# Expert blocks of 128 slots in pairs of two experts, two row loads a pair, stores issued by ScalarE

## The chip, the cores and the metric

The program runs on one core of a Trainium2 chip. The metric is the device time of one execution in microseconds (us). The kernel before took 4134.79 us, the median of three runs (4131.93, 4134.79 and 4146.66 us). The profiled execution that all rows below come from took 4135.22 us; its span from the first to the last instruction is 4133.4 us.

A core has five engines. TensorE (PE) multiplies and transposes matrices, VectorE (DVE), ScalarE (ACT) and GpSimd (POOL) work on elements, SyncE (SP) does no arithmetic and here issues most DMAs. Each engine has a queue of its own, in which a sequencer takes up the instructions in order. Some instructions, such as loads of a register, register arithmetic and the issue of a DMA, are done by that sequencer itself. The profile names them after the queue: SPq is SyncE's, and what stands as PEldq is TensorE's.

## The reference

The reference adds six sublayers in turn to a stream of 128 sequences of 32 tokens with 128 features. The one that matters here is the third, a mixture of 64 experts of which each of the 4096 tokens uses 8:

```python
def _L0_ffn_ref(hidden_states, gate_w, w_gate, w_up, w_down):
    TOP_K = 8
    x = hidden_states.reshape(-1, D)
    scores = jax.nn.softmax(x @ gate_w.T, axis=-1)
    topk_w, topk_ids = jax.lax.top_k(scores, TOP_K)
    topk_w = topk_w / (topk_w.sum(axis=-1, keepdims=True) + 1e-20)
    flat_ids = topk_ids.reshape(-1)
    sort_idx = jnp.argsort(flat_ids)
    sorted_tokens = x[sort_idx // TOP_K]
    group_sizes = jnp.zeros((E,), jnp.int32).at[flat_ids].add(1)
    g = jax.lax.ragged_dot(sorted_tokens, jnp.swapaxes(w_gate, 1, 2), group_sizes)
    u = jax.lax.ragged_dot(sorted_tokens, jnp.swapaxes(w_up, 1, 2), group_sizes)
    out = jax.lax.ragged_dot(jax.nn.silu(g) * u, jnp.swapaxes(w_down, 1, 2), group_sizes)
    unsorted = jnp.zeros_like(out).at[sort_idx].set(out)
    return (unsorted.reshape(B * S, TOP_K, D) * topk_w[..., None]).sum(axis=1)
```

So there are 4096 x 8 = 32768 rows of 128 values, sorted by expert. Each expert has a hidden width of 96.

## The kernel before

The sublayers run one after the other, with a barrier of all engines between stages. The mixture (`experts_one`, L2323) has three stages.

*Routing* (`route_one`, L2110). PE, ACT and DVE compute the scores, the eight experts of each token and the place of each of its rows. In DRAM there is a buffer `xs` with one region per expert, and GpSimd scatters the normalized rows of `acc` into it by 256 indirect DMAs (L2205). Beside it SyncE writes a block of zeros behind the last row of each region (L2194 and L2195), and DVE computes a table `tab` for the next stage: row 0 is the row of `xs` at which a block begins, row 1 the block's expert.

*The expert loop* (L2364 to L2500). A block is 256 rows of one expert, and every expert's last block is only partly filled. 32768 rows make 128 full blocks, and 64 experts can add 64 partly filled ones, so the loop has a fixed `BLOCKS` = 192 steps, written out without a loop instruction. Step `j` goes through these instructions:

- SP, `load(j)` (L2370): a `value_load` takes the block's row out of `tab` into a register (a TENSOR_LOAD and two register instructions at L2373), two more register instructions and the DMA itself follow at L2374. It brings 256 rows, 128 KB, to one of the eight places (`RING`) of `xg`.
- PE, `turn_x(j)` (L2402): two transposes, which wait for the load. DVE copies the result to `xT` (L2477).
- PE, `up(j)`: a `value_load` takes the expert's number (L2407), a register instruction works out where its weights are (L2412), and two products with 192 columns follow. ACT makes silu of the one half (L2453), DVE multiplies it with the other (L2484).
- PE, `turn_h(j)` (L2422): two transposes; ACT copies the result (L2461).
- PE, `down(j)` (L2431): one register instruction and two products with the same expert's down weights. DVE copies the 256 rows to one of eight places of `yk` (L2492).
- SP, `store(j)` (L2380): a DMA of 128 KB to `ys` in DRAM.

Each engine's order is written out by hand. PE interleaves four blocks: `turn_x(j+3)`, `up(j+2)`, `turn_h(j+1)`, `down(j)`. SP issues eight loads, and from then on one store and one load in turn: `store(j)` waits for `yk` of block `j`, and `load(j+8)` stands behind it. `xT`, `hid`, `hT` and the PSUM tiles have two places each, so an engine can be some steps ahead of another.

*The gather* (L2508 to L2543). GpSimd fetches the eight result rows of each token from `ys` by 256 indirect DMAs (L2515), and DVE adds them up with their weights.

Of the kernel before, what the change touches and what calls it, by code (L numbers as in the profile page):

```python
# [16 lines left out]
P = 128  # L17
B, N, D = 128, 32, 128
# [19 lines left out]
ROWS = ["x_bo", "a_bv", "a_bo", "y_bva", "y_bvt", "y_bo", "y_bf", "b_bv", "b_bo", "m_bv", "m_bo"]  # L38

CONSTS = {"ident": 128, "same8": 128, "head8": 16, "head16": 8, "head8s": 16, "head16q": 4, "quad": 16, "own4": 4, "own4s": 4,  # L40
          "pick": 32, "batch": 4, "iota": 8, "one": 1, "upper": 128, "region": 64, "starts": 16, "blocks": 192}


def const_offset(name):
# [1876 lines left out]
E1, F1, TOP1 = 64, 96, 8  # L1921
# [179 lines left out]
    release(nc, S.values())  # L2101


REGION = B * N + 2 * P
BLOCK = 2 * P
BLOCKS = 192
RING = 8


def route_one(nc, sh, d, xs, idx, idy, w8, tab):  # L2110

    x, acc, ident = sh["x"], sh["acc"], sh["ident"]
    E, GR = E1, TILES // MANY
# [5 lines left out]
    with ExitStack() as ctx:  # L2119
        def sb(name, *shape, dt=FP32, p=P):  # L2120
            return ctx.enter_context(nc.sbuf_tensor(f"f_{name}", [p, *shape], dt))

        BF = mybir.dt.bfloat16
# [6 lines left out]
        same, scaled = sb("same", 2, TOP1, E), sb("scaled", 2, TOP1, E)  # L2130
        grown, carry, carry_bf = sb("grown", E), sb("carry", E), sb("carry_bf", E, dt=BF)
        upper, ones = sb("upper", P, dt=BF), sb("ones", P, dt=BF)
        cnt, cmp, nb, nb_bf = sb("cnt", 1, p=E), sb("cmp", 16, p=E), sb("nb", 1, p=E), sb("nb_bf", P, dt=BF, p=E)
        shift, vals, tops = sb("shift", E), sb("vals", TILES, E), sb("tops", TILES, 8)
        last, ind = sb("last", 1, p=E), sb("ind", BLOCKS, dt=BF, p=E)
        line = sb("line", 4, BLOCKS, p=1)
        tails, zeros = sb("tails", E, dt=mybir.dt.int32, p=1), sb("zeros", 2, D)
        ps = ctx.enter_context(nc.psum_tensor("f_ps", [P, MANY, WIDE], FP32))
        block = ctx.enter_context(nc.Block())
        RK = P + E  # L2140
# [48 lines left out]
        @block.sync  # L2189
        def _(sp):  # L2190
            sp.wait_ge(S["zeros"].sem, S["zeros"].upto(0))
            sp.wait_ge(S["tails"].sem, S["tails"].upto(0))
            for e in range(E):
                at = sp.value_load(tails[0:1, e:e + 1], min_val=e * REGION, max_val=e * REGION + B * N)  # L2194
                sp.dma_start(xs[bass.ds(at, BLOCK), :].rearrange("(c p) d -> p c d", p=P), zeros[:, :, :])\  # L2195
                    .then_inc(zeroed.sem, 16)
            sp.wait_ge(zeroed.sem, zeroed.upto(E - 1))

        @block.gpsimd
        def _(pool):  # L2200
            pool.memset(zeros[:, :, :], 0.0).then_inc(S["zeros"].sem, 1)
            for t in range(TILES):
                pool.wait_ge(S["slots"].sem, S["slots"].upto(t // MANY))
                for k in range(TOP1):
                    pool.indirect_dma_start(out=xs, out_offset=bass.IndirectOffsetOnAxis(ap=idx[:, t, k:k + 1], axis=0),  # L2205
                                            in_=acc[:, t, :], in_offset=None).then_inc(scattered.sem, 16)
            pool.wait_ge(scattered.sem, scattered.upto(TILES * TOP1 - 1))
# [115 lines left out]
def experts_one(nc, sh, d):  # L2323

    with ExitStack() as ctx:  # L2325
# [19 lines left out]
        route_one(nc, sh, d, xs, idx, idy, w8, tab)  # L2345

        S = signals(nc, "fe", "xT_turned xT up_made silu hid h_turned hT down_made y_kept")
        x_in = [Signal(nc.alloc_semaphore(name=f"fe_x_in{s}"), 16) for s in range(RING)]
        y_out = [Signal(nc.alloc_semaphore(name=f"fe_y_out{s}"), 16) for s in range(RING)]
        with ExitStack() as inner:  # L2350
            def sbi(name, *shape):
# [2 lines left out]
            xg, yk = sbi("xg", RING, 2, D), sbi("yk", RING, 2, D)  # L2354
# [7 lines left out]
            AHEAD = RING - 1  # L2362
# [4 lines left out]
            @block.sync  # L2367
            def _(sp):
                def load(j):
                    s = j % RING  # L2370
                    if j >= RING:
                        sp.wait_ge(S["xT_turned"].sem, S["xT_turned"].upto(j - RING))
                    at = sp.value_load(tab[0:1, 0, j:j + 1], min_val=0, max_val=E1 * REGION - BLOCK)  # L2373
                    sp.dma_start(xg[:, s, :, :], xs[bass.ds(at, BLOCK), :].rearrange("(c p) d -> p c d", p=P))\  # L2374
                        .then_inc(x_in[s].sem, 16)

                def store(j):
                    s = j % RING
                    sp.wait_ge(S["y_kept"].sem, S["y_kept"].upto(j))
                    sp.dma_start(ys[j * BLOCK:(j + 1) * BLOCK, :].rearrange("(c p) d -> p c d", p=P), yk[:, s, :, :])\  # L2380
                        .then_inc(y_out[s].sem, 16)

                for j in range(AHEAD):
                    load(j)
                for j in range(BLOCKS):
                    if j + AHEAD < BLOCKS:
                        load(j + AHEAD)
                    store(j)
                for s in range(RING):
                    sp.wait_ge(y_out[s].sem, y_out[s].upto(BLOCKS // RING - 1))  # L2390

            @block.tensor
            def _(pe):
                expert = {}

                def turn_x(j):
                    b, s = j % 2, j % RING
                    pe.wait_ge(x_in[s].sem, x_in[s].upto(j // RING))
                    if j >= 2:
                        pe.wait_ge(S["xT"].sem, S["xT"].upto(j - 2))  # L2400
                    for c in range(2):
                        mm = pe.transpose(ps_x[:, b, c * P:(c + 1) * P], xg[:, s, c, :], ident)  # L2402
                    mm.then_inc(S["xT_turned"].sem, 1)

                def up(j):
                    b = j % 2
                    expert[j] = pe.value_load(tab[0:1, 1, j:j + 1], min_val=0, max_val=E1 - 1)  # L2407
                    pe.wait_ge(S["xT"].sem, S["xT"].upto(j))
                    if j >= 2:
                        pe.wait_ge(S["hid"].sem, S["hid"].upto(j - 2))  # L2410
                    for c in range(2):
                        mm = pe.matmul(ps_u[:, b, c * 2 * F1:(c + 1) * 2 * F1], xT[:, b, c * P:(c + 1) * P],  # L2412
                                       weights[:, bass.ds(expert[j], 1), 0:2 * F1], start=True, stop=True)
                    mm.then_inc(S["up_made"].sem, 1)

                def turn_h(j):
                    b = j % 2
                    pe.wait_ge(S["hid"].sem, S["hid"].upto(j))
                    if j >= 2:
                        pe.wait_ge(S["hT"].sem, S["hT"].upto(j - 2))  # L2420
                    for c in range(2):
                        mm = pe.transpose(ps_h[0:F1, b, c * P:(c + 1) * P], hid[:, b, c, :], ident)  # L2422
                    mm.then_inc(S["h_turned"].sem, 1)

                def down(j):
                    b = j % 2
                    pe.wait_ge(S["hT"].sem, S["hT"].upto(j))
                    if j >= 2:
                        pe.wait_ge(S["y_kept"].sem, S["y_kept"].upto(j - 2))
                    for c in range(2):  # L2430
                        mm = pe.matmul(ps_y[:, b, c * D:(c + 1) * D], hT[0:F1, b, c * P:(c + 1) * P],  # L2431
                                       weights[0:F1, bass.ds(expert[j], 1), 2 * F1:2 * F1 + D], start=True, stop=True)
                    mm.then_inc(S["down_made"].sem, 1)

                pe.wait_ge(held.sem, held.upto(0))
                for j in range(-3, BLOCKS):
                    if j + 3 < BLOCKS:
                        turn_x(j + 3)
                    if 0 <= j + 2 < BLOCKS:
                        up(j + 2)  # L2440
                    if 0 <= j + 1 < BLOCKS:
                        turn_h(j + 1)
                    if j >= 0:
                        down(j)

            @block.scalar
            def _(act):
# [15 lines left out]
                for j in range(-2, BLOCKS):  # L2463
                    if j + 2 < BLOCKS:
                        silu(j + 2)
                    if 0 <= j + 1 < BLOCKS:
                        keep_hT(j + 1)
                act.preload_act_table_set("natural_log_exp_and_others")

            @block.vector  # L2470
            def _(dve):
# [22 lines left out]
                for j in range(-3, BLOCKS):  # L2494
                    if j + 3 < BLOCKS:
                        keep_xT(j + 3)
                    if 0 <= j + 2 < BLOCKS:
                        hidden(j + 2)
                    if j >= 0:
                        keep_y(j)  # L2500
# [259 lines left out]
def _constants():  # L2760
# [16 lines left out]
        "starts": np.tile(np.arange(16) * BLOCK, (P, 1)),  # L2777
# [74 lines left out]
```

## Time and profile before

| | |
|---|---|
| time of the profiled execution | 4135.22 us |
| its span | 4133.4 us |
| scatter of the rows by GpSimd | 1134 to 1473 us |
| expert loop: first load issued to last store issued | 1478.6 to 1818.9 us |
| first indirect DMA of the gather | 1822.4 us |
| loads and stores of the loop | 192 and 192, of 128 KB each |

All times in the rows below are in us from the start of the span, unless ns is written. PE is the matmul side of TensorE and PEld its loading of weights; both overlap, so their busy times don't add up. PEclk is the mean clock that TensorE was granted, as a share of 2.4 GHz; its two levels are 1.0 (2.4 GHz) and 0.5 (1.2 GHz). In a timeline, the bracket behind a row says how long the engine had been idle before and who ended that.

### The profile page before, as it was taken

What the parts mean: (1) busy time and instruction counts of PE and PEld (TensorE: products, weight loads), DVE (VectorE), ACT (ScalarE), POOL (GpSimd) and SP (SyncE); (2) the same over time, 40 slices, a digit from 0 to 9 for tenths busy, and PEclk for the clock granted to TensorE, in tenths of its full rate; (3) what the DMA queues carried; (4) which work ended last, traced back from release to release, by engine and by line L of the source; (5) the groups of instructions that cost most, each with busy time, mean ns of one, the idle gap of its engine ahead of it and who ended that gap; (6) DMA issues with size and microseconds to landing.
All of it is one profiled execution on the core that took longest, in us unless ns stands there. A gap on an engine that the chain in (4) does not pass through costs nothing. (4 is left out here: it accounts for less than half of the span.)

```text
span 4133.4 us, 90442 instructions
## 1 busy us (share of the span) xinstructions
PE 3131.0 (76%) x30574; PEld 2540.3 (61%) x30574; DVE 2211.6 (54%) x5834; ACT 1626.0 (39%) x4545; POOL 1441.2 (35%) x2558
## 2 busy tenths in 40 slices
PE   7999999987610069950009999999997777749998
PEld 5666666666510058850008888888886666549998
DVE  5776777765583036643336666666665556661111
ACT  4666666655400023320003333333344556524443
POOL 1222222222177710027765555555553222240000
PEclk9999999999855589985559999999998989959999
DMA  2000000000213135532210000000000000000000
GB/s 78 16 20 20 20 20 15 20 7 1 90 63 116 64 110 152 151 112 53 53 52 17 16 20 15 18 17 15 20 15 1 1 1 1 1 11 11 10 10 20
DMA packets 158236, 150.44 MB, mean 36 GB/s; under 512 B 18680, under 2 KB 137728, under 8 KB 157696
## 3 DMA queue, kind: packets, MB, share of 16 engines
q1 hardware_dynamic: 141696, 114.86, 9.2%
q0 software_dynamic: 16384, 33.59, 2.8%
q8 instruction: 87, 1.43, 0.1%
q14 instruction: 69, 0.57, 0.0%
HBM read 95.95 MB, written 52.43 MB: 36 GB/s over the span
## 5 line engine op out<-in xcount | busy, mean ns | idle before, releaser
L2515 POOL DMA_INDIRECT f_yg<-f_ys,f_idy x256 | 241.6, 944 | 427.3 <-PEq L2325 349.6
L1519 ACT ACTIVATE y_prob<-y_ps_s,y_mx 128x514 f32<-128x514 f32 x256 | 176.5, 689 | 378.9 <-DVE y_mx L1702 378.9
L2205 POOL DMA_INDIRECT f_xs<-acc,f_idx x256 | 255.2, 997 | 102.4 <-issue 83.4
L1332 PEld LDWEIGHTS y_ps_o<-y_v,y_pT 128*128 128x128 f32 x2048 | 248.8, 191 | 58.8 <-issue 42.0
L1332 PE MATMUL y_ps_o<-y_v,y_pT 128*128 128x64 f32 x2048 | 272.0, 276 | 10.1 <-DVE y_om L1773 8.8
L77 POOL TENSOR_TENSOR x_px<-x_prob,consts 128x64 f32<-128x64 f32 x256 | 75.5, 295 | 560.7 <-ACT x_prob L856 560.7
L2653 ACT ACTIVATE g_hid<-g_ps_h,g_b 128x512 f32<-128x512 f32 x256 | 176.1, 688 | 240.4 <-PE g_ps_h L100 237.8
L856 ACT ACTIVATE x_prob<-x_ps_s,x_mx 128x289 f32<-128x289 f32 x512 | 250.8, 496 | 45.9 <-DVE x_mx L1017 42.3
L1375 PE MATMUL y_ps_y<-consts,y_xn 128*128 128x128 f32 x32 | 9.1, 283 | 339.0 <-DVE y_xn L1734 339.0
L2669 DVE SCALAR_TENSOR_TENSOR x<-g_ps_y,g_w_now,x 128x128 f32<-128x128 f32 x256 | 72.1, 345 | 345.4 <-PE g_ps_y L2619 345.4
L1024 DVE COPY x_pT<-x_ps_t 128x512 f32<-128x512 f32 x256 | 177.1, 692 | 143.8 <-PE x_ps_t L644 139.9
L2619 PEld LDWEIGHTS g_ps_y<-g_w,g_hid 128*128 128x128 f32 x2048 | 237.8, 192 | 5.2
L2619 PE MATMUL g_ps_y<-g_w,g_hid 128*128 128x128 f32 x2048 | 238.2, 275 | 0.0
L2402 PE MATMUL fe_ps_x<-consts,fe_xg 128*128 128x128 f32 x384 | 75.9, 279 | 207.8 <-DMA fe_xg<-f_xs 207.5
L1527 ACT ACTIVATE y_pT<-y_ps_t 128x512 f32<-128x512 f32 x256 | 153.1, 598 | 192.7 <-PE y_ps_t L1318 192.6
L1375 PEld LDWEIGHTS y_ps_y<-consts,y_xn 128*128 128x128 f32 x32 | 4.6, 144 | 339.2 <-DVE y_xn L1734 339.2
L1702 DVE TENSOR_REDUCE y_mx<-y_ps_s 128x1 f32<-128x514 f32 x256 | 176.6, 690 | 66.8 <-PE y_ps_s L1304 62.6
L630 PE MATMUL x_ps_s<-x_kT,x_wide 32*128 32x289 f32 x1024 | 195.3, 458 | 3.1 <-issue 3.1
L1017 DVE TENSOR_REDUCE x_mx<-x_ps_s 128x2 f32<-128x578 f32 x256 | 193.1, 754 | 8.0 <-PE x_ps_s L630 3.8
L2477 DVE COPY fe_xT<-fe_ps_x 128x256 f32<-128x256 f32 x192 | 79.9, 416 | 197.4 <-PE fe_ps_x L2402 196.9
L2402 PEld LDWEIGHTS fe_ps_x<-consts,fe_xg 128*128 128x128 f32 x384 | 48.9, 145 | 211.0 <-issue 203.4
L2412 PE MATMUL fe_ps_u<-f_weights,fe_xT 128*128 x768 | 168.2, 342 | 12.3 <-DVE fe_xT L2477 7.3
(442 smaller groups left out, 9052.6 us busy)
## 6 DMA issues: line engine op xcount, KB each, us to landing
fe_xg<-f_xs SPq DMA_DIRECT2D x192, 128.0 KB, 2.2
f_ys<-fe_yk SPq DMA_DIRECT2D x192, 128.0 KB, 2.1
x_ctxT<-ctx_dram SPq DMA_DIRECT2D x32, 514.0 KB, 3.5
y_ctxT<-ctx_dram SPq DMA_DIRECT2D x32, 514.0 KB, 3.5
f_weights<-w_one_dram SPq DMA_DIRECT2D x1, 10240.0 KB, 27.8
f_xs<-f_zeros SPq DMA_DIRECT2D x64, 128.0 KB, 1.8
f_xs<-acc,f_idx POOLq DMA_INDIRECT x256, 2.2
f_yg<-f_ys,f_idy POOLq DMA_INDIRECT x256, 2.5
```

The lines of the kernel that those rows point to most:

```text
L630: mm = pe.matmul(ps_s[:, gg, 0:KEYS], wide[mine, s, b, :, :], kT[mine, b % 2, :], start=True, stop=True)
L856: ins = act.activation(prob[:, p, g, :], ps_s[:, gg, 0:KEYS], ACT.Exp, bias=mx[:, p, g:g + 1], accum_out=den[:, s, b, gg:gg + 1])
L1017: dve.tensor_reduce(mx[:, p, :], ps_s[:, 2 * p:2 * p + 2, 0:KEYS], AX.X, ALU.max, negate=True)\
L1024: dve.tensor_copy(pT[:, u % 2, :, :, :], ps_t[:, :].rearrange("p (g c n) -> p g c n", g=2, c=MC))\
L1332: mm = pe.matmul(ps_o[:, b, at:at + GW], pT[:, u % 2, g, c, :], v[:, b % 2, c, g * D + at:g * D + at + GW], start=(u == 0 and g == 0 and c ...
L1519: ins = act.activation(prob[:, p, :, :], ps_s[:, 2 * p:2 * p + 2, 0:M], ACT.Exp, bias=mx[:, p:p + 1], accum_out=den[:, s, b, p:p + 1])
L1702: dve.tensor_reduce(mx[:, p:p + 1], ps_s[:, 2 * p:2 * p + 2, 0:M], AX.XY, ALU.max, negate=True)\
L2205: pool.indirect_dma_start(out=xs, out_offset=bass.IndirectOffsetOnAxis(ap=idx[:, t, k:k + 1], axis=0), in_=acc[:, t, :], in_offset=None).t ...
L2412: mm = pe.matmul(ps_u[:, b, c * 2 * F1:(c + 1) * 2 * F1], xT[:, b, c * P:(c + 1) * P], weights[:, bass.ds(expert[j], 1), 0:2 * F1], start= ...
L2515: pool.indirect_dma_start(out=yg[:, s, k * D:(k + 1) * D], out_offset=None, in_=ys, in_offset=bass.IndirectOffsetOnAxis(ap=idy[:, t, k:k + ...
L2619: mm = pe.matmul(ps_y[:, n % 2, j * D:(j + 1) * D], hid[:, n % 2, k, j * P:(j + 1) * P], w2[:, s, k, :], start=(k == 0), stop=(k == K - 1))
L2653: act.activation(hid[:, n % 2, k, :], ps_h[:, k, :], ACT.Relu, bias=b1[:, s, k:k + 1])\
```

## The change

Blocks have 128 rows of one expert, and a step works on a pair of two neighbouring blocks, which may belong to two experts. 256 full blocks and 64 partly filled ones make 320, so the loop has 160 steps for 192. Each half of a step has its own row in `xs` and its own expert: SP does two `value_load`s and two DMAs of 64 KB, PE does two `value_load`s and works out the place of the weights for each half. The two halves count on one semaphore of 32. The stores leave SP's queue: ACT issues `store(j-1)` behind `keep_hT(j+1)`, as one DMA of 128 KB as before. With that ACT's queue also holds the final wait for all stores, ahead of the table load that ends the block. SP no longer waits for results; a load waits only for the transposes that free its place in the ring. The regions of `xs` and the blocks of zeros become smaller, the tables longer.

```diff
-REGION = B * N + 2 * P
-BLOCK = 2 * P
-BLOCKS = 192
+REGION = B * N + P
+BLOCK = P
+BLOCKS = 320
+PAIRS = BLOCKS // 2
+STARTS = B * N // BLOCK
...
-                sp.dma_start(xs[bass.ds(at, BLOCK), :].rearrange("(c p) d -> p c d", p=P), zeros[:, :, :])\
+                sp.dma_start(xs[bass.ds(at, BLOCK), :], zeros[:, :])\
                     .then_inc(zeroed.sem, 16)
...
-        x_in = [Signal(nc.alloc_semaphore(name=f"fe_x_in{s}"), 16) for s in range(RING)]
+        x_in = [Signal(nc.alloc_semaphore(name=f"fe_x_in{s}"), 32) for s in range(RING)]
...
-                    at = sp.value_load(tab[0:1, 0, j:j + 1], min_val=0, max_val=E1 * REGION - BLOCK)
-                    sp.dma_start(xg[:, s, :, :], xs[bass.ds(at, BLOCK), :].rearrange("(c p) d -> p c d", p=P))\
-                        .then_inc(x_in[s].sem, 16)
-
-                def store(j):
-                    s = j % RING
-                    sp.wait_ge(S["y_kept"].sem, S["y_kept"].upto(j))
-                    sp.dma_start(ys[j * BLOCK:(j + 1) * BLOCK, :].rearrange("(c p) d -> p c d", p=P), yk[:, s, :, :])\
-                        .then_inc(y_out[s].sem, 16)
-
-                for j in range(AHEAD):
+                    for c in range(2):
+                        at = sp.value_load(tab[0:1, 0, 2 * j + c:2 * j + c + 1], min_val=0,
+                                           max_val=E1 * REGION - BLOCK)
+                        sp.dma_start(xg[:, s, c, :], xs[bass.ds(at, BLOCK), :]).then_inc(x_in[s].sem, 16)
+
+                for j in range(PAIRS):
                     load(j)
-                for j in range(BLOCKS):
-                    if j + AHEAD < BLOCKS:
-                        load(j + AHEAD)
-                    store(j)
-                for s in range(RING):
-                    sp.wait_ge(y_out[s].sem, y_out[s].upto(BLOCKS // RING - 1))
...
-                    expert[j] = pe.value_load(tab[0:1, 1, j:j + 1], min_val=0, max_val=E1 - 1)
+                    expert[j] = [pe.value_load(tab[0:1, 1, 2 * j + c:2 * j + c + 1], min_val=0, max_val=E1 - 1)
+                                 for c in range(2)]
...
                         mm = pe.matmul(ps_u[:, b, c * 2 * F1:(c + 1) * 2 * F1], xT[:, b, c * P:(c + 1) * P],
-                                       weights[:, bass.ds(expert[j], 1), 0:2 * F1], start=True, stop=True)
+                                       weights[:, bass.ds(expert[j][c], 1), 0:2 * F1], start=True, stop=True)
...
-                                       weights[0:F1, bass.ds(expert[j], 1), 2 * F1:2 * F1 + D], start=True, stop=True)
+                                       weights[0:F1, bass.ds(expert[j][c], 1), 2 * F1:2 * F1 + D], start=True, stop=True)
...
+                def store(j):
+                    s = j % RING
+                    act.wait_ge(S["y_kept"].sem, S["y_kept"].upto(j))
+                    act.dma_start(ys[j * 2 * BLOCK:(j + 1) * 2 * BLOCK, :].rearrange("(c p) d -> p c d", p=P),
+                                  yk[:, s, :, :]).then_inc(y_out[s].sem, 16)
+
+                for j in range(-2, PAIRS):
+                    if j + 2 < PAIRS:
                         silu(j + 2)
-                    if 0 <= j + 1 < BLOCKS:
+                    if 0 <= j + 1 < PAIRS:
                         keep_hT(j + 1)
+                    if j >= 1:
+                        store(j - 1)
+                store(PAIRS - 1)
+                for s in range(RING):
+                    act.wait_ge(y_out[s].sem, y_out[s].upto(PAIRS // RING - 1))
                 act.preload_act_table_set("natural_log_exp_and_others")
```

In the middle of the loop, SP's queue before is a load and a store in turn (ISA rows are register instructions; `f_tab` is `tab`, `fe_xg` the rows of a block, `fe_yk` its results):

```order
L2374 DMA fe_xg<-f_xs 128x2x128
L2380 DMA f_ys<-fe_yk 128x2x128
L2373 TENSOR_LOAD f_tab
L2373 ISA x2
L2374 ISA
```

SP's queue now, one load of 128 rows, of which a step has two:

```order
L2375 TENSOR_LOAD f_tab
L2375 ISA x2
L2377 ISA
L2377 DMA fe_xg<-f_xs 128x128
L2375 TENSOR_LOAD f_tab
```

The stores are gone from it, and the four instructions of a load stand twice in each step.

TensorE's queue before, one step from the transposes of the rows to the next ones:

```order
L2402 MATMUL fe_ps_x<-consts,fe_xg 128x128 x2
L2407 TENSOR_LOAD f_tab
L2407 ISA x2
L2412 ISA
L2412 MATMUL fe_ps_u<-f_weights,fe_xT 128x192 x2
L2422 MATMUL fe_ps_h<-consts,fe_hid 96x128 x2
L2431 ISA
L2431 MATMUL fe_ps_y<-f_weights,fe_hT 128x128 x2
```

The same step of TensorE's queue now:

```order
L2392 MATMUL fe_ps_x<-consts,fe_xg 128x128 x2
L2397 TENSOR_LOAD f_tab
L2397 ISA x2
L2397 TENSOR_LOAD f_tab
L2397 ISA x2
L2403 ISA
L2403 MATMUL fe_ps_u<-f_weights,fe_xT 128x192
L2403 ISA
L2403 MATMUL fe_ps_u<-f_weights,fe_xT 128x192
L2413 MATMUL fe_ps_h<-consts,fe_hid 96x128 x2
L2422 ISA
L2422 MATMUL fe_ps_y<-f_weights,fe_hT 128x128
```

A second register load with its two register instructions stands ahead of the products, and each of the two products of `up` and of `down` has a register instruction of its own. The matmuls of a step are the same in number and size.

## Rows read from the trace of the kernel before

**Rows 1.** Copies of results by DVE, and stores: ns min/median/max, first and last start

```profile
L2492 DVE COPY fe_yk<-fe_ps_y x192: 424/425/427, 1488.3 to 1818.4; 128x256 f32<-128x256 f32 x192
L2380 SPq DMA_DIRECT2D f_ys<-fe_yk x192: 359/470/1758, 1488.8 to 1818.9; - x192
```

**Rows 2.** Busy time by stretch

```profile
core 0: us, PE busy (x) PEld busy (x) DVE busy (x) ACT busy (x) POOL busy (x), PEclk, DMA share, GB/s
930.00:1110.00 180.00, 141.45 (x3106) 118.97 (x3105) 103.11 (x329) 99.78 (x284) 42.08 (x58) 0.91 0.00 1
1487.00:1818.00 331.00, 314.54 (x2285) 292.07 (x2285) 203.12 (x571) 115.26 (x383) 0.00 (x0) 0.99 0.52 150
1619.80:1623.20 3.40, 3.40 (x16) 3.18 (x15) 1.21 (x3) 0.79 (x3) 0.00 (x0) 0.50 0.56 165
```

**Rows 3.** Timeline of PE, two neighbouring steps: start, us, line

```profile
1624.80 0.61 PE L2431 MATMUL fe_ps_y<-f_weights,fe_hT 96*128 x4
...
1626.34 0.61 PE L2431 MATMUL fe_ps_y<-f_weights,fe_hT 96*128 x4
```

**Rows 4.** Timeline of SP's queue, one step of the loop

```profile
1497.03 0.37 SPq L2374 DMA_DIRECT2D fe_xg<-f_xs  x1
1497.44 0.47 SPq L2380 DMA_DIRECT2D f_ys<-fe_yk  x1
1498.66 0.37 SPq L2374 DMA_DIRECT2D fe_xg<-f_xs  x1
```

**Rows 5.** Waits of SP's queue: us in total, times, longest us

```profile
SPq L2380 <- DVE fe_yk L2492: 20.9, 41, 1.4
SPq L2373 <- PE fe_ps_x L2402: 2.9, 11, 0.6
```

**Rows 6.** Timeline of PE after a late load: the next two steps

```profile
1617.99 0.44 PE L2402 MATMUL fe_ps_x<-consts,fe_xg 128*128 128x128 f32 x2 [0.83 <-DMA fe_xg<-f_xs]
...
1619.90 0.64 PE L2422 MATMUL fe_ps_h<-consts,fe_hid 128*96 128x128 f32 x2
...
1622.88 0.55 PE L2422 MATMUL fe_ps_h<-consts,fe_hid 128*96 128x128 f32 x2
```

**Rows 7.** Timeline of SP's queue, three loads with no store between

```profile
1484.75 2.63 SPq L2374 DMA_DIRECT2D fe_xg<-f_xs  x3
```

**Rows 8.** An earlier DMA of one row per partition, issue in ns

```profile
L603 SPq DMA_DIRECT2D x_ctxT<-ctx_dram x32: 328/333/425, 13.5 to 835.6; - x32
```

**Rows 9.** Register loads of SP and PE in the loop, and SP's of the zeros

```profile
L2373 SPq TENSOR_LOAD <-f_tab x192: 262/273/504, 1477.9 to 1809.9; - x192
L2407 PEldq TENSOR_LOAD <-f_tab x192: 295/305/572, 1482.0 to 1814.0; - x192
...
L2194 SPq TENSOR_LOAD <-f_tails x64: 264/398/571, 1275.5 to 1354.3; - x64
```

**Rows 10.** TensorE's queue, 1608.25 to 1609.9 us: starts of one step's queue instructions

```profile
L2400 PEldq EVENT_SEMAPHORE  x2: 51/51/51, 1608.3 to 1609.8; - x2
L2407 PEldq TENSOR_LOAD <-f_tab x1: 301/301/301, 1608.4 to 1608.4; - x1
L2410 PEldq EVENT_SEMAPHORE  x1: 51/51/51, 1609.1 to 1609.1; - x1
L2420 PEldq EVENT_SEMAPHORE  x1: 51/51/51, 1609.3 to 1609.3; - x1
L2429 PEldq EVENT_SEMAPHORE  x1: 51/51/51, 1609.6 to 1609.6; - x1
L2431 PEldq FUSED_REGOPS  x1: 46/46/46, 1609.7 to 1609.7; - x1
```

**Rows 11.** Timeline of the loop's end: ACT, DVE, POOL

```profile
1817.54 1.28 ACT L2468 ACT_TABLE_LOAD   x1
...
1818.40 0.42 DVE L2492 COPY fe_yk<-fe_ps_y 128x256 f32<-128x256 f32 x1 [0.35 <-PE fe_ps_y L2431]
...
1822.42 0.98 POOL L2515 DMA_INDIRECT f_yg<-f_ys,f_idy  x1 [349.56 <-PEq L2325]
```

**Rows 12.** Timeline: table written by DVE, last DMA of the scatter

```profile
1279.60 0.24 DVE L2305 CAST f_tab<-f_line 1x192 int32<-1x192 f32 x1
...
1471.90 0.96 POOL L2205 DMA_INDIRECT f_xs<-acc,f_idx  x1 [0.30 <-issue]
```

More of the change, by code:

```diff
@@ L40 @@
 CONSTS = {"ident": 128, "same8": 128, "head8": 16, "head16": 8, "head8s": 16, "head16q": 4, "quad": 16, "own4": 4, "own4s": 4,
-          "pick": 32, "batch": 4, "iota": 8, "one": 1, "upper": 128, "region": 64, "starts": 16, "blocks": 192}
+          "pick": 32, "batch": 4, "iota": 8, "one": 1, "upper": 128, "region": 64, "starts": 32, "blocks": 320}
 def const_offset(name):
@@ L2132, in route_one @@
         upper, ones = sb("upper", P, dt=BF), sb("ones", P, dt=BF)
-        cnt, cmp, nb, nb_bf = sb("cnt", 1, p=E), sb("cmp", 16, p=E), sb("nb", 1, p=E), sb("nb_bf", P, dt=BF, p=E)
+        cnt, cmp, nb, nb_bf = sb("cnt", 1, p=E), sb("cmp", STARTS, p=E), sb("nb", 1, p=E), sb("nb_bf", P, dt=BF, p=E)
         shift, vals, tops = sb("shift", E), sb("vals", TILES, E), sb("tops", TILES, 8)
@@ L2136, in route_one @@
         line = sb("line", 4, BLOCKS, p=1)
-        tails, zeros = sb("tails", E, dt=mybir.dt.int32, p=1), sb("zeros", 2, D)
+        tails, zeros = sb("tails", E, dt=mybir.dt.int32, p=1), sb("zeros", D)
         ps = ctx.enter_context(nc.psum_tensor("f_ps", [P, MANY, WIDE], FP32))
@@ L2200, in _ @@
         def _(pool):
-            pool.memset(zeros[:, :, :], 0.0).then_inc(S["zeros"].sem, 1)
+            pool.memset(zeros[:, :], 0.0).then_inc(S["zeros"].sem, 1)
             for t in range(TILES):
@@ L2361, in experts_one @@
             block = inner.enter_context(nc.Block())
-            AHEAD = RING - 1
             def halves(ps, b, w):
@@ L2431, in down @@
                         mm = pe.matmul(ps_y[:, b, c * D:(c + 1) * D], hT[0:F1, b, c * P:(c + 1) * P],
-                                       weights[0:F1, bass.ds(expert[j], 1), 2 * F1:2 * F1 + D], start=True, stop=True)
+                                       weights[0:F1, bass.ds(expert[j][c], 1), 2 * F1:2 * F1 + D], start=True, stop=True)
                     mm.then_inc(S["down_made"].sem, 1)
                 pe.wait_ge(held.sem, held.upto(0))
-                for j in range(-3, BLOCKS):
-                    if j + 3 < BLOCKS:
+                for j in range(-3, PAIRS):
+                    if j + 3 < PAIRS:
                         turn_x(j + 3)
-                    if 0 <= j + 2 < BLOCKS:
+                    if 0 <= j + 2 < PAIRS:
                         up(j + 2)
-                    if 0 <= j + 1 < BLOCKS:
+                    if 0 <= j + 1 < PAIRS:
                         turn_h(j + 1)
@@ L2461, in keep_hT @@
                     act.activation(hT[0:F1, b, :], ps_h[0:F1, b, 0:2 * P], ACT.Copy).then_inc(S["hT"].sem, 1)
-                for j in range(-2, BLOCKS):
-                    if j + 2 < BLOCKS:
+                def store(j):
[5 more added lines that the diff above has]
+                    if j + 2 < PAIRS:
                         silu(j + 2)
-                    if 0 <= j + 1 < BLOCKS:
+                    if 0 <= j + 1 < PAIRS:
                         keep_hT(j + 1)
+                    if j >= 1:
[3 more added lines that the diff above has]
+                    act.wait_ge(y_out[s].sem, y_out[s].upto(PAIRS // RING - 1))
                 act.preload_act_table_set("natural_log_exp_and_others")
@@ L2492, in keep_y @@
                     dve.tensor_copy(yk[:, s, :, :], halves(ps_y, b, D)).then_inc(S["y_kept"].sem, 1)
-                for j in range(-3, BLOCKS):
-                    if j + 3 < BLOCKS:
+                for j in range(-3, PAIRS):
+                    if j + 3 < PAIRS:
                         keep_xT(j + 3)
-                    if 0 <= j + 2 < BLOCKS:
+                    if 0 <= j + 2 < PAIRS:
                         hidden(j + 2)
@@ L2776, in _constants @@
         "region": np.tile(np.arange(E1) * REGION + 1, (P, 1)),
-        "starts": np.tile(np.arange(16) * BLOCK, (P, 1)),
+        "starts": np.tile(np.arange(STARTS) * BLOCK, (P, 1)),
         "blocks": np.tile(np.arange(BLOCKS), (P, 1)),
```

## The prediction

> **What bounds the kernel now.** I began with the expert loop as a whole. DVE's copies of the results run from 1488.3 to 1818.4 us [rows 1]: 191 steps in 330.1 us, 1.728 us each. No other stage changes, so the question is what makes a step 1.73 us and what will make it then. Busy time by stretch comes next [rows 2]: in the loop PE is busy for 314.5 of 331 us, which looks like a kernel bound by TensorE, and the DMA engines are at 0.52. The timeline of PE contradicts the first reading: undisturbed, a step takes 1626.34 - 1624.80 = 1.54 us [rows 3]. 192 such steps would be 296 us. PE catches up with something slower and then loses its lead again.
>
> That is SP's queue. From one load to the next, with a store between, it takes 1498.66 - 1497.03 = 1.63 us [rows 4], more than PE's 1.54. Of the loop's 331 us SP waited only 20.9 us for results and 2.9 us for a free place in the ring [rows 5]; the rest it spent issuing. A store that takes up to 1.76 us to issue, against a median of 0.47 [rows 1], explains how 1.63 becomes a mean of 1.73. So the loop is bound by the time in which SP issues one load and one store. One late load shows what that does to PE: it starts at 1617.99 after 0.83 us of idleness that the load ended [rows 6].
>
> **The change part by part.** *SP.* The store goes, 0.47 us of issue. A second load comes, with its own register load and register instructions. Three loads without a store between take 2.63 us from the first issue's start to the last one's end [rows 7]; less the last issue (0.37, as in [rows 4]) that is 2.26 us for two, 1.13 us per load. A pair has two: 2.26 us for 1.63. The DMA is half as large. The nearest row for one row per partition is another DMA whose issue takes 333 ns [rows 8] for 0.37; with that, a pair takes 2.18 us. From the other side, SP's register load had a median of 398 ns for the zeros and 273 ns here [rows 9]; with 398, 2.51 us. I take 2.26, from the loop's own loads. A price near half of it has no row, but none excludes it; it is a rival below.
>
> *PE.* The matmuls of a step stay as they are, 1.54 us. But PE's queue must also work through register loads, waits and addresses, and a register load does not run beside the next instruction of its own queue. L2400 is its wait ahead of the transposes, L2410 that of `up`, L2420 of `turn_h` and L2429 of `down`; L2431 is `down`'s address. One step of the queue, from L2400 to L2400, goes from 1608.3 to 1609.8 us: 1.5 us [rows 10]. The stretch from L2420 to L2429 takes 0.3 us, though pushing two products between L2431 and L2400 takes 0.1 and here there are two transposes; so 0.2 us was a wait, and unhindered the queue needs 1.3 us. It is hidden behind the 1.54 us of matmuls, just. The change adds one register load with its two instructions, 1608.4 to 1609.1: 0.7 us, and two instructions for addresses, by the step from L2429 to L2431 0.1 us each. That gives 2.2 us, or 2.4 if the wait stays. I take 2.3 us. The cover of 1.54 us is gone: PE's own queue becomes longer than PE's work, and as long as SP's.
>
> *The step.* The longer of the two queues sets it: 2.3 us. What the long issues cost before, 1.73 - 1.63 = 0.10 us a step, I keep by half, since SP now runs up to eight pairs ahead and waits for no result: 2.35 us. A load that waits for its place in the ring holds back later loads alone.
>
> One rule speaks of the register load. Its median in the loop is 273 ns on SP and 305 on PE [rows 9]. The Trainium skill, "DMA: Bandwidth & Descriptors", section "Latency and other measured facts", gives a floor of about 600 ns for one. The 384 loads here lie under it, so the measurement decides; by the page's figure PE's queue would need about 0.6 us more in a step, an estimate.
>
> *ACT.* It issues the stores: 0.47 us beside 115.3 / 331 x 1.73 = 0.60 us of work in a step [rows 1, 2]. 1.07 us of 2.35 hides in ACT's idle time. The store of pair j-1 waits for DVE's copy, and `silu(j+2)` stands behind it, then DVE's product and PE's `turn_h`. That copy comes a step before ACT gets there, so I count nothing; a long issue of 1.76 us would hold the next silu for 1.3 us, less than the slack of a step that PE's queue leaves.
>
> *Start and end.* The first transpose now needs two loads: +1.1 us, first copy at 1489.4. At the end DVE's last copy is at 1818.4 and the gather starts at 1822.4, 4.0 us later [rows 11]. ACT's table load, 1.28 us, ended before the last store landed; now it stands behind the wait for it: 5.3 us.
>
> *What costs nothing.* The zeros and the longer tables: `tab` is done at 1279.6 us, the scatter that the stage ends with runs to 1472.9 [rows 12]. 128 more columns on a few rows of 0.3 us would have to become 190 us to show; without that cover they are about 2 us.
>
> **The sum**, in the profiled execution's time of 4135.2 us, which is 0.4 us from the median of the runs: the gather starts at 1489.4 + 159 x 2.35 + 5.3 = 1868.4 us instead of 1822.4. +46.0 us, 4181 us. In general 4135.2 - 327.7 + 159 x step: 2.06 us a step would change nothing. A change under 0.5%, 20.7 us, counts as none here: that is a step between 1.93 and 2.19 us. With 2.25 to 2.45 us the forecast itself spans 4165 to 4197.
>
> **Rivals.** *TensorE's clock falls in the loop.* After the late load PE was granted 0.50, 1.2 GHz, from 1619.8 to 1623.2 us, and a step took 1622.88 - 1619.90 = 3.0 us [rows 2, 6]. Then PE would have idled about 0.8 us of every step, which makes that likelier. Against it: the idle stretches are short and regular, and the stage from 930 to 1110 us, whose PE is busy for 141 of 180 us, was still granted 0.91 [rows 2]. With 0.91 the clock is low for 18% of the time: 1 / (0.82/2.35 + 0.18/3.0) = 2.45 us, 4196 us; low for half of the time, 2.64 us and 4227. The Trainium skill, "TensorE: Matmul & The Clock Gate", section "HAM oscillation — how this bites in real kernels", says that waits between bursts of matmuls can throttle the clock again and again. By that rule it is this rival; the stage before 1110 us bears it out only in part.
>
> *Register loads get slower* when two queues do twice as many. For it: 398 ns for the zeros, and up to 572 ns on PE [rows 9]. With 0.125 us more on each of two, PE's queue takes 2.6 us: 4221 us. Against it: in the loop both queues load already, at 273 and 305.
>
> *PE's register loads stay hidden*, because its queue gets so far ahead that only SP counts, and SP takes 2.18. For it: 1.5 us of queue is hidden today. Against it: one queue works in series, and 2.2 us do not fit behind 1.54. Time 4154 us: no change by the bound above.
>
> *Faster.* The issue of a DMA goes by its rows, so half a load costs 0.19 us less: 0.94 us, a pair 1.88. And PE's second register load runs in the shadow of the first, so that only the load's 0.3 us is added: 1.3 + 0.3 + 0.2 = 1.8. A step of 1.9 us gives 4110 us. It decides only if both hold, below 1.93. Against it: 0.33 us for a DMA of one row per partition against 0.37 for two [rows 4, 8].
>
> **How the numbers follow.** The forecast 0.64, the clock 0.15, slow register loads 0.06, SP alone 0.10, faster 0.05. Slower by over 0.5% is the first three, 0.85; within 0.5% SP alone, 0.10; faster 0.05. The range reaches down to SP alone, 4154, and up between the two prices of the clock, 4212.
>
> **What would show it.** After the change the loads of a pair stand 2.2 to 2.4 us apart in SP's queue, with no store between; PE has an idle time of some 0.7 us ahead of the first product of `up` in every step, ended by "issue" and not by a load; the copies of results are 2.35 us apart; ACT's share rises by the stores and nobody waits for ACT. If PE's idle time is ended by loads instead, SP is the bound, and the same step has another cause. If neither is late and the copies are under 1.93 us apart, the prices of the register loads were wrong. A granted clock under 0.9 in the loop speaks for the first rival.

## The result and the profile after

The changed kernel takes 4187.3 us (median of 4 runs, 4179.0 to 4189.5) against 4136.8 us for the kernel before (4 runs, 4131.9 to 4146.7). The ratio is 1.0115, with a 95% interval of 1.0092 to 1.0139: slower. The prediction said 4181 us, slower, in a range of 4154 to 4212. The profiled execution after is the fastest of the four, 4179.0 us with a span of 4177.2 us; why the other three lie 8 to 10 us above it was not looked into.

First, as before, the copies of the results and the stores, now of 160 steps (ns min/median/max, first and last start):

```profile
L2494 DVE COPY fe_yk<-fe_ps_y x160: 424/425/426, 1494.8 to 1862.1; 128x256 f32<-128x256 f32 x160
L2457 ACTq DMA_DIRECT2D f_ys<-fe_yk x160: 366/366/416, 1496.5 to 1862.6; - x160
```

159 steps in 367.3 us: 2.310 us each, where [rows 1] gave 1.728. The loop has 32 steps fewer and is longer all the same.

Busy time in the loop:

```profile
core 0: us, PE busy (x) PEld busy (x) DVE busy (x) ACT busy (x) POOL busy (x), PEclk, DMA share, GB/s
1490.00:1860.00 370.00, 286.48 (x1903) 243.51 (x1901) 167.62 (x475) 95.66 (x319) 0.00 (x0) 1.00 0.41 112
```

Every engine has room: PE is busy for 0.77 of the loop ([rows 2]: 0.95), the DMA engines for 0.41. The granted clock is 1.00, so no matmul is slower than before. Who waits, in the same loop:

```profile
ACT fe_act L2444 <- PE fe_ps_u L2403: 281.8, 160, 7.9
DVE fe_hid L2486 <- ACT fe_act L2444: 204.1, 160, 2.5
PEld fe_ps_u L2403 <- issue: 122.0, 160, 1.4
PE fe_ps_u L2403 <- issue: 63.1, 126, 0.6
PE fe_ps_u L2403 <- DVE fe_xT L2479: 20.8, 32, 1.2
PEld fe_ps_x L2392 <- DMA fe_xg<-f_xs: 1.7, 1, 1.7
...
PE fe_ps_u L2403 <- DVE fe_hid L2486: 0.6, 1, 0.6
```

ACT waits for PE, and DVE for ACT behind it, which is normal where PE leads. PE's weight loads wait ahead of the product `up` in all 160 steps, and what ends this wait is "issue": nothing another engine or a DMA does. (For the matmul itself DVE's copy of the transposes came last in 32 of them.) A load of rows ended PE's idleness once, at the start. The timeline of two neighbouring steps:

```profile
1600.81 0.62 PEld L2403 LDWEIGHTS fe_ps_u<-f_weights,fe_xT 128*128 128x128 f32 x4 [0.77 <-issue]
1600.82 0.91 PE L2403 MATMUL fe_ps_u<-f_weights,fe_xT 128*128 x4 [0.54 <-issue]
...
1602.23 0.39 PE L2392 MATMUL fe_ps_x<-consts,fe_xg 128*128 128x128 f32 x2
...
1603.14 0.62 PEld L2403 LDWEIGHTS fe_ps_u<-f_weights,fe_xT 128*128 128x128 f32 x4 [0.77 <-issue]
```

1603.14 - 1600.81 = 2.33 us a step. For 0.77 us of it PE loads no weights, for 0.54 us it does not multiply. In PE's queue this is what stands in that time, from 1600.85 to 1603.2 us:

```profile
L2390 PEldq EVENT_SEMAPHORE  x1: 51/51/51, 1601.5 to 1601.5; - x1
L2397 PEldq TENSOR_LOAD <-f_tab x2: 296/297/298, 1601.6 to 1602.3; - x2
L2397 PEldq FUSED_REGOPS  x2: 151/151/151, 1602.0 to 1602.6; - x2
L2397 PEldq SEQ_ASSERT  x2: 18/18/18, 1602.2 to 1602.9; - x2
L2401 PEldq EVENT_SEMAPHORE  x1: 51/51/51, 1602.9 to 1602.9; - x1
```

The two expert numbers of a pair take from 1601.6 to 1602.9, 1.3 us, 0.65 each: a register load of 0.30, the two instructions that check the range, 0.15 and 0.02, and the gaps around them. They begin while the matmuls that were already handed over still run, and end after PE has run out of them.

SP's queue, in the whole loop:

```profile
L2375 SPq TENSOR_LOAD <-f_tab x320: 262/268/541, 1481.1 to 1850.6; - x160
L2377 SPq DMA_DIRECT2D fe_xg<-f_xs x320: 332/333/1000, 1481.8 to 1851.3; - x160
```

319 distances in 369.5 us are 1.158 us per load, 2.317 us per pair. No wait of SP's for PE is listed in the loop, though the ring would have made SP wait had it been faster. So SP's queue is as long as PE's step, 2.317 and 2.310 us, and neither is late for the other. In the step shown PE's queue is not held up by rows either: its register load starts at 1601.6, 0.1 us behind the wait for rows at L2390. Whether each of the two would hold the step by itself, this trace alone cannot say.

The loop's end:

```profile
1862.11 0.42 DVE L2494 COPY fe_yk<-fe_ps_y 128x256 f32<-128x256 f32 x1 [0.35 <-PE fe_ps_y L2422]
1864.47 1.28 ACT L2470 ACT_TABLE_LOAD   x1 [3.24 <-DMA f_ys<-fe_yk]
1867.33 0.98 POOL L2517 DMA_INDIRECT f_yg<-f_ys,f_idy  x1 [391.30 <-PEq L2327]
```

The table load now stands behind the last stores, and the gather starts 5.2 us after the last copy; in [rows 11] it was 4.0.

The gather starts 1867.33 - 1822.42 = 44.9 us later than before. The loop from first to last copy gives 367.3 - 330.1 = 37.2 of it, the first copy is 6.5 us later, the end 1.2 us longer.

### The profile page after: what moved, and what is told of

It reads as the page before. It is cut to its first block and busy times, and to the rows that moved or that the text cites. A ratio compares the mean times of both kernels' runs of the same rounds, so it can differ in the third digit from the quotient of the medians.

```text
span 4177.2 us, 90601 instructions
## 1 busy us (share of the span) xinstructions
PE 3103.3 (74%) x30190; PEld 2490.9 (60%) x30190; DVE 2176.6 (52%) x5738; ACT 1606.6 (38%) x4481; POOL 1444.7 (35%) x2558
## 5 line engine op out<-in xcount | busy, mean ns | idle before, releaser
L2392 PE MATMUL fe_ps_x<-consts,fe_xg 128*128 128x128 f32 x320 | 62.5, 276 | 205.4 <-DMA fe_xg<-f_xs 205.4
L2403 PE MATMUL fe_ps_u<-f_weights,fe_xT 128*128 x640 | 147.5, 353 | 84.5 <-issue 63.1
L2403 PEld LDWEIGHTS fe_ps_u<-f_weights,fe_xT 128*128 128x128 f32 x640 | 100.6, 190 | 122.0 <-issue 122.0
L2479 DVE COPY fe_xT<-fe_ps_x 128x256 f32<-128x256 f32 x160 | 66.4, 415 | 194.1 <-PE fe_ps_x L2392 194.1
```

## The experiments

My theory: two serial queues of nearly the same length, SP's two loads and PE's two register loads, set the step together, and the stores' move to ACT is a gain that they hide. Rivals: one of the two alone is the bound; or the cost lies in the smaller loads or in the stores on ACT. The first four kernels ran on one chip (kernel before there: 4139.7 us, median of 7), the last four on another (4141.4 us, median of 7).

**PE's second register load taken away.**

```diff
-                    expert[j] = [pe.value_load(tab[0:1, 1, 2 * j + c:2 * j + c + 1], ...) for c in range(2)]
+                    expert[j] = pe.value_load(tab[0:1, 1, 2 * j:2 * j + 1], ...)
... both halves of `up` and `down` then use expert[j]
```

> The changed kernel, but PE loads one expert number per pair and uses it for both halves (the second half gets the wrong expert's weights). This takes a register load and two address instructions, about 0.85 us, out of PE's queue in each of 160 steps. Theory (SP's queue and PE's queue are both about 2.3 us long, each a bound by itself): SP's two loads still take 2.2 to 2.3 us, so the time stays near 4187, at 4172 to 4190, and PE's idle time is now ended by loads instead of by issue. Rival one, PE's queue alone sets the step: the step falls to 1.55 to 1.65 us, 4067 to 4083 us. Rival two, SP alone sets it already: the time is unchanged within 3 us and PE's idle time in the changed kernel only followed SP.

Measured: 4180.3 us, inside the range of the theory; ratio to before 1.0101 (1.0084 to 1.0118), 2.313 us a step. Its copies, and PE's waits from 1495 to 1800 us:

```profile
L2493 DVE COPY fe_yk<-fe_ps_y x160: 423/424/426, 1491.0 to 1858.7; 128x256 f32<-128x256 f32 x160
```

```profile
PEld fe_ps_u L2402 <- issue: 72.2, 117, 1.1
...
PEld fe_ps_x L2392 <- DMA fe_xg<-f_xs: 21.6, 42, 1.9
```

The step is as long as before the edit. Loads now end PE's idleness 42 times, ahead of the transposes, but "issue" still ends it 117 times, where I had expected loads in its place. PE's queue shows why, with SP's waits from 1495 to 1800 us behind it:

```profile
L2390 PEldq EVENT_SEMAPHORE  x1: 51/51/51, 1602.3 to 1602.3; - x1
L2397 PEldq TENSOR_LOAD <-f_tab x1: 303/303/303, 1603.2 to 1603.2; - x1
```

```profile
SPq L2375 <- PE fe_ps_x L2392: 3.5, 14, 0.5
```

The queue comes to its wait for rows at 1602.3 us, and the register load behind it starts 0.9 us later; in the changed kernel it was 0.1. Meanwhile PE still has matmuls that were handed over earlier, so the wait is listed nowhere, and PE runs dry only later, ahead of `up`. Over the 96 steps that begin from 1495 to 1720 us, this distance exceeds the usual 0.126 us by 85.8 us in all; in the changed kernel it was 1.7. So PE's queue now waits for SP, SP waits for almost nothing, and SP alone holds the step at 2.31 us. The rival that PE's register loads alone are the bound falls. And "issue" ahead of `up` does not tell a queue of PE's that is too long from one that a late load held up.

**SP's second load taken away.** One register load and one DMA of 128 KB for a pair; the regions end in 256 rows of zeros again, as before the change.

```diff
-                    for c in range(2):
-                        at = sp.value_load(tab[0:1, 0, 2 * j + c:2 * j + c + 1], ...)
-                        sp.dma_start(xg[:, s, c, :], xs[bass.ds(at, BLOCK), :]).then_inc(x_in[s].sem, 16)
+                    at = sp.value_load(tab[0:1, 0, 2 * j:2 * j + 1], ...)
+                    sp.dma_start(xg[:, s, :, :], xs[bass.ds(at, 2 * BLOCK), :].rearrange("(c p) d -> p c d", p=P))\
+                        .then_inc(x_in[s].sem, 32)
... and the larger regions and blocks of zeros
```

> The changed kernel, but SP brings the 256 rows of a pair with one register load and one DMA of 128 KB, from the first half's place (the second half gets wrong rows; the blocks of zeros are 256 rows again). SP's queue falls from 2.3 to 1.13 us a step. Theory (two bounds of nearly the same length): PE's queue still needs 2.25 to 2.3 us, so 4175 to 4190 us. Rival, SP alone sets the step: 1.55 to 1.65 us, 4067 to 4083 us.

Measured: 4174.8 us, at the lower edge of the 4175 to 4190 expected; ratio 1.0085 (1.0068 to 1.0102), 2.299 us a step. The copies, and a wait of SP's and one of PE's from 1495 to 1800 us:

```profile
L2493 DVE COPY fe_yk<-fe_ps_y x160: 423/425/426, 1489.4 to 1855.0; 128x256 f32<-128x256 f32 x160
```

```profile
SPq L2374 <- PE fe_ps_x L2391: 98.5, 128, 1.1
```

```profile
PEld fe_ps_u L2402 <- issue: 99.4, 131, 0.9
```

Now SP has time to spare, 0.77 us on average in 128 of some 133 steps, and PE's queue alone holds the step at 2.30. The rival that SP alone is the bound falls too.

**Both taken away**, by the two edits above.

> Both edits at once: one load of 128 KB and one expert number per pair, with 160 steps and the stores on ACT (the second halves are wrong in rows and weights). Theory: both queues are short, 1.13 and about 1.4 us, PE's matmuls set the step at 1.54 to 1.62 us: 4062 to 4078 us. If the DMA engines or the stores on ACT were the bound, the step would stay above 2 us and the time above 4130.

Measured: 4064.3 us, as the theory had it; ratio 0.9821 (0.9805 to 0.9837), 1.577 us a step:

```profile
L2492 DVE COPY fe_yk<-fe_ps_y x160: 423/424/426, 1492.2 to 1742.9; 128x256 f32<-128x256 f32 x160
```

```profile
1495.00:1725.00 230.00, 229.53 (x1739) 219.36 (x1738) 153.90 (x435) 86.57 (x290) 0.00 (x0) 1.00 0.61 168
```

Against the changed kernel the one edit gives 1.0115 - 1.0101, about 0.1%, which is within the noise, the other 0.3%, which is hardly clear of it, and both together 2.9%. That is two limits of the same height. PE is busy for 229.5 of 230 us, stores on ACT and all. SP's queue is not at the 1.13 us expected: its loads follow each other at 1.56 us, with a register load of 617 ns in the median, so it only just keeps pace.

**The kernel before with its stores on ACT**, 192 steps.

```diff
-                    store(j)    # SP, behind load(j + AHEAD)
+                    if j >= 1:  # ACT, behind keep_hT(j + 1)
+                        store(j - 1)
```

> The kernel before with one part of the change alone: ACT issues the stores, 192 steps of one expert each. Theory (SP's issue of a load and a store, 1.63 us, was the bound before): SP falls to 1.13 us, PE's matmuls set the step at 1.54 to 1.60 us, 25 to 36 us less over 191 steps, 1.3 us more at the end for ACT's table load: 4102 to 4114 us. Rival, PE was the bound before and SP only kept pace: 4134 to 4140 us.

Measured: 4114.2 us, at the upper edge of the 4102 to 4114 expected; ratio 0.9942 (0.9926 to 0.9959), 1.600 us a step:

```profile
L2491 DVE COPY fe_yk<-fe_ps_y x192: 423/425/426, 1488.4 to 1794.0; 128x256 f32<-128x256 f32 x192
L2454 ACTq DMA_DIRECT2D f_ys<-fe_yk x192: 366/367/1302, 1489.4 to 1794.5; - x192
```

```profile
1495.00:1725.00 230.00, 229.97 (x1715) 217.11 (x1715) 151.10 (x429) 85.81 (x286) 0.00 (x0) 1.00 0.60 166
```

```profile
SPq L2373 <- PE fe_ps_x L2390: 62.3, 131, 0.7
```

SP, which before waited 2.9 us in the whole loop for a free place in the ring [rows 5], now waits 62.3 us of 230 for it, and PE is busy throughout. So SP's issue was the bound before, and the stores' move by itself is worth 0.6%. The kernel before this edit and the changed kernel differ by 32 steps too: 4114.2 here against 4064.3 for the run with one load and one expert number, both with PE full, puts the fewer steps at some 50 us.

**The changed kernel with its stores back on SP.**

```diff
-                    if j >= 1:          # ACT
-                        store(j - 1)
+                    if j + AHEAD < PAIRS:   # SP, AHEAD = RING - 1
+                        load(j + AHEAD)
+                    store(j)
```

> The changed kernel with the stores back in SP's queue, in the order of the kernel before. Theory (SP's queue is a bound by itself): a store adds 0.47 us of issue and 0.04 us around it to SP's 2.3 us, so the step becomes 2.75 to 2.85 us, 70 to 86 us more than the changed kernel: 4257 to 4273 us. Rival, PE's queue alone sets the step and SP has room: below 4200 us. Rival, the stores on ACT cost time in the changed kernel: the time falls below 4187.

Measured: 4246.4 us, below the 4257 to 4273 expected; ratio 1.0253 (1.0236 to 1.027), 2.713 us a step. Its copies and stores:

```profile
L2496 DVE COPY fe_yk<-fe_ps_y x160: 423/425/426, 1494.4 to 1925.7; 128x256 f32<-128x256 f32 x160
L2382 SPq DMA_DIRECT2D f_ys<-fe_yk x160: 359/434/1335, 1498.5 to 1926.1; - x160
```

The step grows by 0.40 us, about the 0.43 us of one store's issue, somewhat less than the 0.47 and 0.04 that I had put in. SP's queue is the bound: from 1500 to 1900 us it waited 0.6 us for results and 0.6 us for a place in the ring. The stores on ACT are not what made the change slow: they save 1.4% of it.

**A third register load on PE**, whose value nothing uses.

```diff
                                  for c in range(2)]
+                    pe.value_load(tab[0:1, 1, 2 * j:2 * j + 1], min_val=0, max_val=E1 - 1)
```

> The changed kernel with a third, unused register load and its two instructions in PE's queue in each step: the suspected cost once more. Theory (PE's queue is serial, 0.64 us per register load with its check): the step goes from 2.31 to 2.89 to 2.95 us, 92 to 102 us more: 4279 to 4289 us. Rival (register loads of one queue overlap, only the 0.3 us of the load itself counts): a step of 2.55 to 2.65 us, 4225 to 4241 us.

Measured: 4308.9 us, above the 4279 to 4289 expected; ratio 1.0406 (1.0388 to 1.0423), 3.092 us a step. Copies, the register loads, and SP's wait from 1500 to 1900 us:

```profile
L2495 DVE COPY fe_yk<-fe_ps_y x160: 423/424/426, 1496.4 to 1988.0; 128x256 f32<-128x256 f32 x160
```

```profile
L2397 PEldq TENSOR_LOAD <-f_tab x320: 294/298/492, 1487.6 to 1981.1; - x160
L2399 PEldq TENSOR_LOAD <-f_tab x160: 296/447/581, 1489.1 to 1981.7; - x160
```

```profile
SPq L2375 <- PE fe_ps_x L2392: 100.4, 117, 1.1
```

+0.78 us, all of it in the step: nothing of a register load is hidden once PE's queue is the longer one. The step is longer than I expected by 0.14 us and more: this load took 447 ns where the two ahead of it took 298. That is about the difference; why the third is slower isn't shown.

**One register load for the two numbers of a pair**, on SP and on PE, without the instructions that check their range (the table is cut to that range where it is made). The matmuls, DMAs and steps are those of the changed kernel.

```diff
-                    expert[j] = [pe.value_load(tab[0:1, 1, 2 * j + c:2 * j + c + 1], ...) for c in range(2)]
+                    _, expert[j] = nc.values_load_multi_w_load_instructions(tab[0:1, 1, 2 * j:2 * j + 2],
+                        engines=[mybir.EngineType.PE], ..., skip_runtime_bounds_check_because=...)
... the same for SP's two row numbers
```

> The changed kernel, but one register load brings the two values of a pair, on SP and on PE, and the two instructions that check the value's range are left out (the table is in range by the way it is made); the output is complete. Theory (the register work of both queues is the whole loss): SP's queue falls to 1.5 to 1.65 us, PE's to about 1.35, and the step is set by PE's matmuls or just by SP, 1.56 to 1.68 us: 4065 to 4086 us. If the second DMA of a pair itself were the cost, SP would stay above 2 us and the time above 4130.

Measured: 4083.2 us, near the upper end of the 4065 to 4086 expected; ratio 0.9864 (0.9848 to 0.988), 1.687 us a step, just above the 1.56 to 1.68 expected.

**One register load for eight numbers**, those of four pairs.

```diff
+                    if j % 4 == 0:
+                        _, found = nc.values_load_multi_w_load_instructions(tab[0:1, 1, 2 * j:2 * j + 8], ...)
+                        for k in range(4):
+                            expert[j + k] = found[2 * k:2 * k + 2]
... the same for SP's row numbers
```

> As the kernel with two values per load, but one register load brings eight values, for four pairs, on SP and on PE. Theory: SP's queue falls to about 1.3 us a step, PE's matmuls alone set it at 1.56 to 1.60 us: 4062 to 4074 us, no slower than with two values per load. Rival (a register load costs by the number of values): the gain over two values per load is nil or negative.

Measured: 4057.0 us, below the 4062 to 4074 expected; ratio 0.9794 (0.9778 to 0.9811), 1.547 us a step, ahead of both kernels. Copies of the two kernels, and busy time of the second:

```profile
L2496 DVE COPY fe_yk<-fe_ps_y x160: 423/425/426, 1493.5 to 1761.7; 128x256 f32<-128x256 f32 x160
```

```profile
L2504 DVE COPY fe_yk<-fe_ps_y x160: 423/425/426, 1491.1 to 1737.1; 128x256 f32<-128x256 f32 x160
```

```profile
1500.00:1700.00 200.00, 199.79 (x1544) 193.50 (x1543) 136.06 (x386) 77.27 (x258) 0.00 (x0) 1.00 0.63 172
```

SP still issues two loads of 64 KB in each step here, so the smaller DMAs are not the cost. The register work is. With it spread over four pairs the step is at PE's undisturbed 1.54 us [rows 3], and the 32 steps saved show: the ratio is 0.9794, where 192 steps with the stores on ACT gave 0.9942. Fewer loads and the missing range checks were changed together in these two runs, so their shares are not told apart.

## Why the prediction was right

**The mechanism.** Right. The step became the length of two serial queues, with PE's idle time ahead of `up`, 0.77 us for weight loads and 0.54 for matmuls, ended by "issue" (forecast: some 0.7). The first three experiments show that either queue alone holds the step there and that shortening only one of them gains next to nothing; the prediction said "as long as SP's", and that it was. Its sign for this, idle time ended by "issue" and not by a load, could not have decided it: where SP alone was the bound, with one expert number per pair, "issue" still ended most of PE's waits. Another sign did not come: ACT's share of busy time fell, from 115.3 / 331 = 0.35 to 95.7 / 370 = 0.26, because the step is longer and the profile does not count the issue of a DMA as busy.

**SP's pair**, 2.26 us, came out at 2.317, inside its bounds. The issue of one load took 333 ns, as in the nearest row for one row per partition [rows 8], and not 0.37. Yet the lower bound of 2.18 isn't reached. A stretch without a long issue shows why:

```profile
1650.53 7.21 SPq L2377 DMA_DIRECT2D fe_xg<-f_xs  x7
```

(7.21 - 0.33) / 6 = 1.147 us per load; less the issue that is 0.81 us of register work, where [rows 7] gave 1.13 - 0.37 = 0.76. Three of the seven register loads in this stretch took some 370 ns instead of 268. A pair is 2.29 us so, and the rest, some 0.02 us, is long issues: the mean issue is 344 ns, with the median at 333.

**PE's queue**, 2.2 to 2.4, chosen 2.3: 2.33 in the step shown. The second register load costs 0.65 us with its instructions; I had read 0.7.

**The step** was forecast as 2.35 and is 2.310. The 0.05 for long issues, half of what they had cost before, was too much: with ACT's stores at no more than 416 ns and SP's loads alone they cost 0.02 on SP and nothing that shows on PE. The 0.10 from which it was halved need not have been long issues alone: SP's waits of 20.9 and 2.9 us [rows 5] are 0.12 us in each of 191 steps, and the changed queue has none. The term was (2.35 - 2.310) x 159 = 6.4 us too large.

**The start** was 5.4 us too small. The first copy is 6.5 us later, not 1.1. Of that 3.2 us came from ahead of the loop: the scatter's last DMA starts at 1475.07 us, in [rows 12] at 1471.90. The scatter's first DMA was already 2.9 us later, at 1137.1 instead of 1134.2, and GpSimd's work near 1005 us, in an earlier sublayer that the change leaves alone, 3.0 us. So nearly all of the 3.2 us is none of the change's doing. 1.0 us is the second load that the first transposes wait for, as forecast. The rest, 2.3 us, I missed. In the timelines of the two kernels, the first transposes; of before:

```profile
1478.63 8.76 SPq L2374 DMA_DIRECT2D fe_xg<-f_xs  x8
...
1480.76 0.66 PE L2402 MATMUL fe_ps_x<-consts,fe_xg 128*128 128x128 f32 x2 [203.02 <-DMA fe_xg<-f_xs]
```

And of after:

```profile
1475.07 0.96 POOL L2207 DMA_INDIRECT f_xs<-acc,f_idx  x1 [0.30 <-issue]
...
1481.81 12.76 SPq L2377 DMA_DIRECT2D fe_xg<-f_xs  x12
...
1484.95 0.66 PE L2392 MATMUL fe_ps_x<-consts,fe_xg 128*128 128x128 f32 x2 [204.03 <-DMA fe_xg<-f_xs]
```

From SP's first load to PE's first matmul it was 2.13 us and is 3.14; from there to the first copy of a result 7.5 us and now 9.9. Three products `up`, each with a register load more, stand in PE's queue ahead of the first `down`, and the next pairs' rows arrive two loads apart. The runs show both limits here too. The first transposes with one expert number per pair, then with one load per pair:

```profile
1481.37 0.66 PE L2392 MATMUL fe_ps_x<-consts,fe_xg 128*128 128x128 f32 x2 [203.56 <-DMA fe_xg<-f_xs]
```

```profile
1480.17 0.66 PE L2391 MATMUL fe_ps_x<-consts,fe_xg 128*128 128x128 f32 x2 [202.74 <-DMA fe_xg<-f_xs]
```

To the first copies, at 1491.0 and 1489.4 us, it is 9.6 and 9.2 us; with both edits it is 7.6, as before the change. So either limit alone costs most of the 2.3 us.

The sum, 46.0 us, came within 1.1 us of the 44.9 measured. That is luck in part: 6.4 us too much in the steps and 5.4 too little at the start, 3.2 of them from ahead of the loop.

**The end**, 5.3 us: 5.2. **ACT** hides the stores, as forecast: PE waited once, 0.6 us, for `fe_hid`, to which ACT's work leads.

**The rivals.** *The clock*: wrong. PE goes 0.54 us of every 2.33 without a matmul, and the grant stays at 1.00, 2.4 GHz. The Trainium skill, "TensorE: Matmul & The Clock Gate", section "HAM oscillation — how this bites in real kernels", has the clock fall again and again in a loop whose waits for data, between bursts of matmuls, are longer than these. The trace doesn't show it here. *Slower register loads*: wrong for the changed kernel; the medians are 268 and 298 ns, against 273 and 305 in [rows 9], though 60 of SP's 320 took over 350. *SP alone, PE's loads hidden*: wrong, as the run with one load per pair shows. *Faster*: both of its conditions failed; the issue is 333 ns for half the rows, and the third register load shows that none runs in the shadow of another.

## What to carry to other kernels

A step is as long as its longest queue, and the instructions that fetch numbers for addresses belong to the queue: here one took 0.65 us with its range check, against 1.54 us of matmuls in a step. When a change halves the unit of work, count how many such fetches each queue makes per step before counting the steps saved, and fetch many numbers at once. When two queues have become equally long, curing one shows nothing; test both together before giving up either. And where a wait is ended by "issue", look in the engine's own queue whether it was held up by somebody else some instructions earlier.

## What had not been expected of the hardware

- A store's issue was shorter on ACT than on SP: 128 KB from the same tile took a median of 470 ns and up to 1758 on SP [rows 1], and in the changed kernel 366 ns and at most 416 on ACT. Back on SP it was 434 and up to 1335. Long ones do occur on ACT: up to 1302 with 192 steps. The Trainium skill, "DMA: Bandwidth & Descriptors", section "Issuing engines are not separate DMA queues", calls the sequencer time that is saved by issuing elsewhere usually small beside the DMA itself. The trace agrees: 0.37 us of issue beside a median of 1.9 us from issue to landing. But the issue was what SP was short of, and the move alone gave 0.6%.
- A register load's duration depends on what surrounds it. SP's took a median of 268 ns with two in a pair and 670 in the kernel that has one per pair, where SP waits for PE anyway. Waiting alone is not the reason: with 192 steps and the stores on ACT SP waits too, and the median is 302. What makes it longer isn't settled.

```profile
L2374 SPq TENSOR_LOAD <-f_tab x160: 276/670/851, 1477.2 to 1830.3; - x160
```

- Loading eight numbers at once took PE 623 ns at the median, twice a single load and not eight times:

```profile
L2404 PEldq TENSOR_LOAD <-f_tab x40: 587/623/929, 1485.0 to 1728.4; - x40
```

- A PE that the profile shows as busy throughout can still have several paces: 1.600 us a step with 192 steps, 1.577 and 1.547 with 160, all three with over 99% busy. Its ends are modelled, so the step is the measure and not the share. PE's queue tells them apart. Measured from the shortest distance that occurs behind each of its waits, it is held up for 0.05 and 0.07 us a step in the first two (from 1495 to 1720 us), so it hardly waits there, and for 0.39 us in the third. Its register load took 476 and 438 ns in the first two, against 305 in [rows 9]:

```profile
L2395 PEldq TENSOR_LOAD <-f_tab x192: 297/476/720, 1481.9 to 1789.4; - x192
```

  So the prediction's 1.3 us for PE's unhindered queue did not hold where SP was out of the way. That the longer register load makes these two paces was not tested.
